# Two expert layers that begin inside the attentions ahead of them, one norm from the moments of another, and masks over diagonal blocks

**Profile.** One profiled execution on the slowest core, in us unless ns is written; L12 is line 12 of the kernel. 1 busy time (PEld: TensorE's weight loads), 2 busy tenths in 40 slices (PEclk: granted clock), 3 DMA queues, 4 the chain that ended last, 5 costly groups with the idle time before them and its releaser, 6 DMA issues.

```text
span 1469.4 us, 26756 instructions
## 1 busy us (share of the span) xinstructions
PE 1193.6 (81%) x9106; PEld 834.7 (57%) x9106; DVE 1054.7 (72%) x2951; ACT 728.8 (50%) x1186; POOL 418.9 (29%) x645
## 2 busy tenths in 40 slices
PE   5989888999978777767778783777788999978887
PEld 3766667888843333356344442666676444437776
DVE  7878866666666777547898985687875666647886
ACT  5454523333236667646676772443333566634442
POOL 5545431000142333014555432132313323200110
PEclk9999998999977999978798886899888999988999
DMA  8000000000000000000000000000000000000000
GB/s 333 1 1 1 1 1 1 0 0 0 0 1 1 1 0 1 1 1 1 1 2 0 1 2 0 1 1 1 1 1 1 2 2 0 1 1 1 1 1 29
DMA packets 5846, 14.57 MB, mean 10 GB/s; under 512 B 240, under 2 KB 4464, under 8 KB 5360
## 3 DMA queue, kind: packets, MB, share of 16 engines
q1 hardware_dynamic: 5744, 13.26, 2.4%
HBM read 12.21 MB, written 1.05 MB: 9 GB/s over the span
## 4 chain that ended last, share of the span: by engine, by line
issue 36%; PE 30%; DVE 15%; POOL 5%; DVEq 5%; ACT 4%; POOLq 4%; DMA 1%; SPq 0%; ACTq 0%
PE PS L1840 5%; PE PS L1849 3%; PE PS L1254 3%; PE PS L1202 2%; PE PS L1196 2%; PE PS L1179 2%; PE PS L1404 2%; PE PS L1094 2%; POOL trs L412 1%; DVE mx L2123 1%; POOLq L411 1%; PE PS L1093 1%; PE PS L1071 1%; POOL hrs L412 1%; DVE sbuf L2030 1%
## 5 line engine op out<-in xcount | busy, mean ns | idle before, releaser
L2123 DVE TENSOR_REDUCE mx<-PS 128x2 f32<-128x512 f32 (+1 forms) x256 | 155.6, 620 | 82.1 <-PE PS L1202 73.3
L727 ACT ACTIVATE w_l0f<-PS 128x512 f32<-128x512 f32 (+1 forms) x256 | 137.2, 543 | 102.5 <-PE PS L1209 99.6
L410 POOL TENSOR_TENSOR tve<-tmv,eps 128x2 f32<-128x2 f32 x64 | 15.3, 240 | 513.8 <-DVE tmv L1911 317.3
L1840 PE MATMUL PS<-hT_padded,w_l0f 128*128 128x256 f32 x512 | 122.8, 386 | 0.0
L1840 PEld LDWEIGHTS PS<-hT_padded,w_l0f 128*128 128x128 f32 x512 | 95.1, 195 | 11.2
L1003 ACT ACTIVATE sg<-PS 128x512 f32<-128x512 f32 x64 | 38.2, 597 | 120.8 <-PE PS L1840 120.7
L1556 PE MATMUL PS<-w_l2f,y 128*128 128x128 f32 x512 | 77.8, 301 | 14.7 <-DVE acc L2405 8.2
L1556 PEld LDWEIGHTS PS<-w_l2f,y 128*128 128x128 f32 x512 | 74.1, 214 | 22.3 <-ACT y L839 12.0
L3046 DVE TENSOR_TENSOR y<-sg,PS 128x512 f32<-128x512 f32 x64 | 44.0, 687 | 50.9 <-ACT sg L1003 43.7
L2217 DVE SCALAR_TENSOR_TENSOR w_l0f<-w_l0f 128x768 f32<-128x768 f32 x64 | 67.0, 1046 | 11.3 <-ACT w_l0f L784 10.4
L1196 PE MATMUL PS<-w_cbf 128*128 128x384 bf16 x256 | 69.9, 342 | 5.8 <-DVE mx L2123 2.7
(11 more groups left out here) (495 smaller groups left out, 3264.6 us busy)
## 6 DMA issues: line engine op xcount, KB each, us to landing
w_l0f<-in_l0f SPq DMA_DIRECT2D x1, 3076.0 KB, 18.2
w_l2f<-in_l2f SPq DMA_DIRECT2D x1, 2214.0 KB, 18.9
w_l3f<-in_l3f SPq DMA_DIRECT2D x1, 1736.0 KB, 22.5
w_l0a<-in_l0a SPq DMA_DIRECT2D x1, 960.0 KB, 7.5
result<-X SPq DMA_DIRECT2D x1, 896.0 KB, 4.6
X<-in_x SPq DMA_DIRECT2D x1, 768.0 KB, 11.4
w_l1f<-in_l1f SPq DMA_DIRECT2D x1, 582.0 KB, 14.8
PT<-in_cbf SPq DMA_DIRECT2D x1, 576.0 KB, 9.2
```

The costliest lines, as they stand in the source:

```text
L727: act.activation(P8[:, hh % 8, 0:width], PS[:, hh % 2, 0:width], ACT.Exp, scale=SM_SCALE).then_inc(a["pt"], 1)
L1840: ins = pe.matmul(PS[:, 2 * (c % 2) + g, b * L:(b + 1) * L], w("l0f", "w1")[:, at:at + P], hT[:], start=True, stop=True)
L2123: dve.tensor_reduce(mx[:, hh, 0:nm], PS[:, 2 + hh % 2, 0:nm * keys].rearrange("p (t k) -> p t k", t=nm), AX.X, ALU.max).then_inc(a["mx"], 1)
```

**Starting point.**

| | before |
|---|---|
| profiled execution, time | 1471.18 us |
| profiled execution, span | 1469.4 us |
| TensorE (PE) busy | 1193.6 us, 81% |
| TensorE weight loads (PEld) | 834.7 us, 57% |
| VectorE (DVE) busy | 1054.7 us, 72% |
| ScalarE (ACT) busy | 728.8 us, 50% |
| GpSimd (POOL) busy | 418.9 us, 29% |
| mean granted TensorE clock | 0.906 of full speed |

**Reference program.**

```python
def reference(...):
    x = x + _layernorm(_L0_attn_ref(_layernorm(x), ...))
    x = x + _layernorm(_L0_ffn_ref(_layernorm(x), ...))
    x = x + _layernorm(_L1_attn_ref(_layernorm(x), ...))
    x = x + _layernorm(_L1_ffn_ref(_layernorm(x), ...))
    x = x + _layernorm(_L2_attn_ref(_layernorm(x), ...))   # causal, 16 heads of 8, polynomial weights
    x = x + _layernorm(_L2_ffn_ref(_layernorm(x), ...))    # below
    x = x + _layernorm(_L3_attn_ref(_layernorm(x), ...))   # causal softmax, 16 query heads, one key head
    x = x + _layernorm(_L3_ffn_ref(_layernorm(x), ...))    # below

def _L2_ffn_ref(hidden, ...):
    ln1 = _layer_norm(hidden, ln1_weight, ln1_bias)      # a norm of a norm: eps 1e-5 in both
    # a short causal attention over the 8 units at each token position, then
    h1 = hidden + proj
    ln2 = _layer_norm(h1, ln2_weight, ln2_bias)
    probs = softmax(ln2 @ router); top_p, top_i = top_k(probs, 2); top_p = top_p / top_p.sum()
    # 8 experts with a limited number of rows each, gelu(x @ w1) @ w2
    return h1 + moe_out

def _L3_ffn_ref(hidden, ...):
    scores = sigmoid(x @ w_gate.T)                       # 16 experts in 4 groups
    # the best 2 groups by their two best scores, the best 4 experts in them, shares by their sum
    return routed + shared                               # swiglu experts, and one for all tokens
```

**Change tried.** There are four parts. The prologue of the third expert layer is spread over the iterations 7 and 8 of the attention ahead of it, on all engines; the part from the second half of unit 1's short attention on stays behind. The prologue of the last expert layer is spread over the iterations 7 and 8 of the last attention, and its first two chunks of products with it. The inner norm of the third expert layer takes its inverse deviation from the variance v of the outer one, as ((1 + eps) v + eps^2)^-0.5, and reads the state itself, so that its own statistics go; the gate there selects on the exponentials without dividing by their sum. In the last attention the mask covers the two diagonal blocks alone (256 columns), the three blocks of 128x128 are separate matmuls, and the third starts its own accumulation. The slots `PG` move to other tiles, since `H1` and `PT` are now in use earlier.

```diff
+        PG = [room[:, 768 * n:768 * (n + 1)] for room, slots in
+              ((W["l1a"], 1), (W["l1f"], 1), (y[:].rearrange("p a b -> p (a b)"), 1), (W["l0a"], 3), (cb_flat, 2))
+              for n in range(slots)]
...
 # GpSimd: both norms from one variance, in L2_ATTN's iterations
+                    def state_rstds(u):
+                        pool.wait_ge(m_xst, u + 1)
+                        pool.tensor_tensor(xve[:, 0:T], xmv[:, :, 1], eps[:], ALU.add)
+                        pool.tensor_scalar(xve[:, T:2 * T], xmv[:, :, 1], 1.0 + EPS, EPS * EPS, ALU.mult, ALU.add)
+                        pool.drain()
+                        pool.tensor_tensor(xrs[:], xve[:], mhalf2[:], ALU.pow).then_inc(m_xrs, 1)
...
+                        if last:
+                            state_rstds(0)
                         if within(i, 0):
                             values_for(i, par)
+                        if last:
+                            state_rstds(1)
+                            state_rstds(2)
+                            all_key_products(0)
+                        if behind:
+                            all_value_products(0)
+                            all_key_products(1)
+                            head_rstd(head0[L2_FFN] + 2)
                         if within(i, -1):
                             tail_rstd(i + tail0[l])
+                        if behind:
+                            all_value_products(1)
...
 # TensorE, L3_ATTN
                     def score_mask(bank, mask):
-                        pe.matmul(PS[:, bank, 0:384], identb, w("cbf", mask), start=True, stop=False,
-                                  skip_group_check=True)
+                        pe.matmul(PS[:, bank, 0:L], identb, w("cbf", mask), start=True, stop=False, skip_group_check=True)
+                    blocks = ((0, 0), (1, 1), (1, 0)) if causal else range(T)
+                    def max_block(hh, n, par):
+                        b, r = 2 + hh % 2, 64 * (hh % 2)
+                        if causal:
+                            tq, tk = blocks[n]
+                            return pe.matmul(PS[:, b, n * P:(n + 1) * P],
+                                             QTs[par][r:r + PARTS, hh // 2, tq * P:(tq + 1) * P],
+                                             KTs[par][r:r + PARTS, 0, tk * P:(tk + 1) * P],
+                                             start=n == 2, stop=True, skip_group_check=True)
...
+                            if behind and k == 0:
+                                pe.wait_ge(a["pt"], NB * NH)
+                                up(0, 0)
+                            if behind and k == 1:
+                                up(0, 1)
+                            if last and k == 5:
+                                pe.wait_ge(a["mev"], 2 * NB)
+                                router(0)
+                            if last and k == 13:
+                                state_transpose(1)
+                                router(1)
...
 # VectorE, L3_ATTN
+                            if behind and k == 2:
+                                ties("rank16", E16)
...
+                                shares()
+                            if last and k == 5:
+                                logits(0)
+                                state_stats(1)
...
+                            if last and k == 10:
+                                plus_one(0)
+                                inverse()
+                                head_norm(X, 1, head0[L3_FFN] + 2)
+                                two_and_two()
...
+                                logits(1)
...
 # TensorE, L2_ATTN
+                            if behind and p == 2:
+                                pe.wait_ge(a["pt"], NB * (NH // 2))
+                                short_transpose(0)
+                            if last and p == 2:
+                                inner_transpose(0, 7)
+                            if last and p == 3:
+                                short_qkv(0, 7)
+                            if last and p == 5:
+                                inner_transpose(1, 7)
+                            if last and p == 7:
+                                short_qkv(1, 7)
+                            if behind and p == 3:
+                                short_project(0)
+                            if behind and p == 5:
+                                inner_transpose(2)
+                            if behind and p == 6:
+                                head_transpose(L2_FFN, 0)
+                                short_qkv(2)
...
 # VectorE, L2_ATTN
+                            if last and p == 4:
+                                some_key_products(0, mine)
+                                dve.drain()
+                                short_scores(0)
+                            if behind and p == 0:
+                                short_sum(0)
+                                for n in mine:
+                                    value_products(dve, 0, n)
+                                dve.drain()
+                                dve.reciprocal(sm2[:], sm2[:])
+                                short_values(0)
+                                dve.drain()
+                                short_share(0)
+                                some_key_products(1, mine)
+                            if behind and p == 2:
+                                short_scores(1)
+                                short_add(0)
+                                short_less_max(1)
+                                state_stats(0)
+                                state_moments()
+                            if behind and p == 5:
+                                head_norm(H1, 0, head0[L2_FFN] + 2)
+                                short_sum(1)
...
 # VectorE, L2_FFN
-                        if N:
-                            inner_stats(n)
-                        if N:
-                            inner_moments()
-                        if G:
-                            gate_sum(g)
-                        if G:
-                            gate_inverse()
-                        if G:
-                            gate_parts(g)
```

More of the change, by code:

```diff
@@ L464, in one @@
                             split_queries(pool, l, par)
+                        if isinstance(i, int) and i == NB and l == L3_ATTN:
+                            head_rstd(head0[L3_FFN] + 2)
                         if within(i, -1):
@@ L486, in one @@
                             split_keys(pool, l)
+                        last, behind = isinstance(i, int) and i == NB - 1, isinstance(i, int) and i == NB
+                        if last:
+                            state_rstds(0)
                         if within(i, 0):
@@ L728, in weigh, with gate_exp, state_copy @@
                                        scale=SM_SCALE).then_inc(a["pt"], 1)
+                    if l == L3_ATTN:
+                        f = FF[L3_FFN]
+                        def gate_exp(u):
+                            act.wait_ge(f["ge"], u + 1)
+                            act.activation(ex[:], lg[:], ACT.Exp, scale=-1.0).then_inc(f["gx"], 1)
+                        def state_copy(u):
+                            act.wait_ge(hd_tr, u + (head0[L3_FFN] + 1))
+                            act.activation(last_hTs[u % 3], TR, ACT.Copy).then_inc(hd_hT, 1)
                     def one(i, par):
                         A, M, B, D = within(i, 0), within(i, 1), within(i, 2), within(i, -1)
+                        last, behind = (isinstance(i, int) and i == NB - 1 + n and l == L3_ATTN for n in range(2))
                         lo, hi = slice(0, half), slice(half, 2 * half)
@@ L743, in one @@
                                 outputs_copy(i - 1)
+                            if behind and k == 3:
+                                gate_exp(1)
                             if k == 6 and B and l == L1_ATTN:
@@ L753, in one @@
                                 parts_copy(i + 2, ntr - 2, KTs[par][:, 0:1] if l == L3_ATTN else KTs[par][:, hi])
+                            if last and k == 7:
+                                gate_exp(0)
+                            if last and k == 13:
+                                state_copy(1)
                             if k == 15 and A:
@@ L787, in weigh, with inner_copy, short_exp, short_copy @@
                            .then_inc(a["pt"], 1)
+                    def inner_copy(u, bank=1):
+                        act.wait_ge(m_tr, u + 1)
+                        act.activation(n1T[:], PS[:, bank, 0:L], ACT.Identity, scale=w("l2f", "ln1w"),
+                                       bias=w("l2f", "ln1b")).then_inc(m_n1T, 1)
+                    def short_exp(u):
+                        act.wait_ge(m_sc, u + 1)
+                        act.activation(short(ex2, u), short(sc2, u), ACT.Exp).then_inc(m_ex, 1)
+                    def short_copy(u):
+                        act.wait_ge(m_aT, u + 1)
```

(77 more changed lines are left out.)

648 lines of the change are left out of this document (246 added, 402 removed).

**Effect.** Faster: a run takes 2.8% less time than it did.

The changed kernel takes 1428.57 us (median of four executions, 1423.39 to 1429.44) against 1468.3 us of the kernel before, timed beside it (median of four); the ratio is 0.9722, 95% interval 0.9696 to 0.9747. The profiled execution took 1429.44 us. The first fence holds two lines of its page, the span and the busy times of the engines.

What follows compares the result with a forecast made beforehand. Chains of short steps over several engines were taken to set the time at the first seam, with TensorE partly idle at the second. 15 + 4 + 16 + 1 = 36 us off 1466.97 gave 1431, held back to 1433, range 1412 to 1455.

Steps and rivals of the forecast that it cites:

- First seam: Between the third attention's last add and the third expert layer's first large product: of 26.1 us, 15 us gained.
- Loop of the third expert layer: Second norm's moments and three small gate steps leave VectorE's loop: 0.5 us for each of eight units, 4 us gained.
- Last seam: From last attention into last expert layer: router, selection and first products move under the attention's tail, 16 us gained.
- Masks: In the last attention, 256 masks fall from 384 to 256 columns and each 256-column block becomes two: 1 us gained.
- The way to a slower kernel: Split blocks cost 16 us, 256 more weight loads 24 us, seams give back only 16 us: 1491 us, chance 0.04.

**Why the prediction was right, and where its sum was not.**

The prediction was 1433 us in a range of 1412 to 1455, and the kernel takes 1428.57 us. The main cause is the one forecast: two prologues, chains of short steps in which each engine waits for another, were taken out of the seams between layers and run under the last two iterations of the attentions ahead of them. By the traces the seams give 28.4 us of the 41.8 us of span (90.06 to 72.02 us, and 76.86 to 66.54). With the third expert layer's prologue alone put back the first seam took 86.52 us, and with the last one's alone the other took 75.83 us: 14.5 and 9.3 us for the two moves, or some 2 us more, as far as these stretches differ between traces. The single terms were less good than their sum. That the sum came so near is in part luck: one term was 7 us too large, and others too small made up for it.

**First seam, 15 us forecast.** It was reasoned that of the 26.1 us between the attention's last add and the first large product, 6 would come back behind the tail and 5 as a longer last iteration. The move measured 14.5 us, so the term was right, though gain and price were both larger. Against the kernel with this prologue alone put back, 22.3 us are gone behind the attention's last add (54.71 to 32.37 us), and the attention's last two units pay 7.8 (31.81 to 39.65). All of the price is in the first of these two units (25.73 us against 17.73), in which VectorE has 55 instructions instead of 25 and TensorE waits 2.61 us for the new layer's norm; the last unit takes 13.92 us against 14.08. Not in the sum were 3.5 us more, by which the seam is shorter than before even with the prologue put back. The chain itself is shorter, since the second norm reads the first one's variance and the gate doesn't divide; that this is the reason is argued, not shown by a run.

**Loop of the third expert layer, 4 us forecast as half a microsecond a unit.** It measured 8.3 us (168.33 to 160.05). The step that was mis-sized priced the removed operations by their time on VectorE, one after the other. With the gate alone put back (its three steps, and its later signal to TensorE) the loop took 160.68 us, with the norm's own statistics alone 160.24, with both 167.68; with the loop's code unchanged it lies between 160.03 and 160.40. In these traces, then, either part alone stays hidden, and both together cost 7.6 us. Each is one execution, and the times of the whole kernel, 2.8, 4.9 and 8.8 us above the change with 3 us or more of uncertainty each, would allow the two parts to add.

What goes with the long loop is TensorE's rank product (it counts the rows that an expert has already). It waited 9.5 us for the gate on VectorE before and 7.5 with both back, and does not wait for it with the change. But of the 7.6 us only 3.2 are more time without a matmul on TensorE; the other 4.4 are longer busy time for the same 799 matmuls. In the two stretches with most of the loss, 29.20 and 28.98 us with both back against 27.51 and 25.72, the granted clock was 0.82 and 0.76 against 0.88 and 0.93. How the waits and the clock hang together was not separated. The mean clock of the loop does not decide it: it was 0.90 in the loop of 167.68 us, and 0.90 in one of 160.03, with the prologue ahead put back. That run also excludes that the loop is shorter because it is entered at a higher clock, since the seam ahead of it was at 0.68. The Trainium skill, page "TensorE: Matmul & The Clock Gate", section "HAM oscillation", describes a kernel whose TensorE waits for a transfer in every tile and starts the next tile at the lower clock; the granted clocks of the two stretches agree in direction, with waits for VectorE, and none of these runs holds the clock fixed.

**Last seam, 16 us forecast.** It measured 9.3 us by putting it back. Two steps were mis-sized. The 25 us at low clock, less 7 for the attention's tail, were counted as gained, 18 us; but products of the new layer already ran in that stretch, and the third chunk of products moved from 16.0 to 1.0 us behind the last add, between adds 14.2 us. The price was put at 2 us, and the attention's tail is 3.3 us longer. In the tail, the output's statistics wait 1.5 us on VectorE behind the selection (the projection ends at 1283.58 us, they start at 1285.13), and a transpose waits 0.6 us on TensorE behind a chunk of early products; the rest of the 3.3 us is not accounted for. The last 1.6 us are in the new layer's second unit, whose 95 matmuls took 18.76 us at a granted clock of 0.91 against 17.12 at 1.00. This is no fixed price: two other traces with the early start have the unit at 17.12 and 17.36 us.

**Masks, 1 us forecast.** They measured 5.2 us: with 384-column masks and two blocks back, units 0 to 6 took 124.18 us against 119.02. The prediction saw that durations overlap and then let the higher count of instructions eat the smaller count of columns. By durations the change is a loss: the mask fell from 342 to 285 ns, while the 256-column block of 299 ns became two of about 237. Yet a unit became 1 us shorter. In the same stretch TensorE's busy time fell by 8.6 us (112.53 to 103.97) and its weight loads rose by 5.3, so the extra loads were covered. How much is the smaller mask and how much the split was not tried. The Trainium skill, page "Trainium Kernel Development and Optimization", section "Performance Expectations", calls matmul busy time a bad measure of how near a kernel is to its limit, because matmuls are pipelined. The trace agrees: with the old masks TensorE was busy for 112.53 of 124.18 us, 91%, and still 5.2 us could go.

**The way to a slower kernel** (split blocks and weight loads at full duration, seams at half) did not come about: masks and blocks together gained, and the seams gave more than half. In the sum, 36 us against 41.8 in the traces, the 7 us too many of the last seam are outweighed by 4 us too few in the loop, 4 in the masks and 3.5 in the first seam beyond the move; 1 us is left over.

**What to carry to other kernels.**

A prologue made of short steps on several engines is worth taking under the last iterations of the loop ahead. Price it by the distance between the same two events in both places, and charge what it delays in the loop's own tail: here 22 us fell to 14.5 of gain at one seam and 14 to 9 at the other. Two removals from one chain need not add: in the traces here either one alone gives nearly all of the 7.6 us, and the other 0.6 or less on top, so undo them singly and together before crediting either. Cutting columns at the price of more, smaller matmuls can pay where weight loads stay covered; the stretch tells it, the durations of single matmuls don't.

**What the runs showed of the hardware that was not expected.**

Stretches with the same instructions differ by some 3 to 5 us from one kernel's trace to another's, without regard to the edit. From the last add of the third expert layer to the first of the last attention it is 53.08 us with the change, 53.00 with the inner norm back in the loop and 56.38 with the third expert layer's prologue put back. The last expert layer takes 104.40 us from its first to its last add with the change and 107.67 with the gate of the third one put back. Part of that is the clock: from its unit 3 to its unit 4 the same 95 matmuls took 17.13 us at a granted clock of 1.00 in the first trace and 18.79 us at 0.91 in the second. Why the clock differs there is not shown.

The first unit of the third attention takes 47.89 us before and 50.68 after. In that unit GpSimd copies the keys into the first of three parts (`KS`, 128x768). The copy took 2.68 us in the six traces in which the unit takes 50.6 to 50.9 us, and 0.94 us in the two in which it takes 47.9 (the kernel before, and the change with the last prologue put back). VectorE's next step on a 128x768 tile began at 727.32 us before, when the copy (726.36 to 727.30) was over; after, it began at 726.91, with the copy running since 726.74. No run changes this alone, and the four steps on the keys, 6.3 us instead of 4.8, are not the whole of the 2.8 us. An effect of 5 us in a kernel of 1430 us is therefore read better from its own stretch than from the whole time.
